# A four-layer kernel with an attention, a mixture, a scan and a second mixture: the scan over the first half of the tokens becomes sixteen weighted sums, and both mixtures and the attention are re-ordered

## The chip, the cores and the metric

The program runs on all 8 cores of one Trainium2 chip. The time is the device time of the slowest core in microseconds (us). Four batches of 1024 tokens are shared out: two cores to a batch, each of which writes 512 tokens. A core of a second half also reads the 512 tokens before its own, since attention and scan carry a state along the tokens; a core of a first half reads zeros there, and a factor `carry` (0 or 1) cuts that state off. All cores run the same instructions.

## The reference, cut to what matters

Every layer is `x = x + layernorm(layer(layernorm(x)))` over 128 features.

```
attention: q,k = elu(.)+1, v;  state = cumsum(k outer v);  o = q . state;  o @ Wo + bo      (16 heads of 8)
mixture 1: softmax over 16 experts, the best 2, hidden 64 each, plus one shared expert of 128
scan:      x = silu(conv4(rmsnorm(x)*w @ in_w) + b);  delta = softplus(x @ Wd1 @ Wd2 + b)
           B, C = x @ WB, x @ WC                                                          (N = 16)
           h[e,n] = exp(delta[e]*A[e,n]) * h[e,n] + delta[e]*x[e]*B[n]                     (256 x 16 states)
           y[e] = sum_n h[e,n]*C[n] + x[e]*D[e];  y = y * silu(skip);  x + y @ out_w
mixture 2: softmax over the best 2 of 8 experts, silu(h1)*h2, hidden 341
```

## The kernel before

The 1024 tokens of a core are 8 tiles of 128, in two groups of 512 (`GROUPS`, `GW`). The second group holds the core's own tokens, the first only feeds the state. Attention (`ATTN`) and the first mixture (`MOE0`, 9 blocks of 128 hidden units per group) run over both groups, the second mixture (`MOE1`, 22 blocks) over the second alone. There is no loop over stages: for each engine a written-out table, `ORDER`, lists its steps, and the step functions wait on semaphores. Each engine works its list strictly in order.

**The scan before.** For each of the 16 states n and each group, TensorE spreads row B[n] over the partitions (`row`, L1547), ScalarE copies it to SBUF (`copy_B`, L902) and forms exp(delta*A) (`decay`, L892, two halves of 128 channels), GpSimd multiplies (delta*x) by B into `mdB` (`input_product`, L661; four of them on VectorE, L1237) and VectorE runs the recurrence with `tensor_tensor_scan` (`scan_step`, L1260). In the first group only the last column is used, as the entry of the second group (tile `kept`). In the second group VectorE multiplies the states (`mh`) by C (`output_product`, L1268, tile `mP`), and TensorE adds the 16 products up in PSUM with an identity (`add_state`, L1556). All operands of the scan lie in SBUF.

**A mixture block before.** Gate and up projections of three fp32r passes each (`split_product`, L1380 to L1384: high times high, low times high, high times low), `silu` on ScalarE (L805), `product` on VectorE (L1161), the routing weight on GpSimd (`weigh`, L632, from a copy of the row by ScalarE, L788), the split into a high part on ScalarE (`high`, L796) and a low part on VectorE (`low`, L1152), and the down projection in three passes. Weights arrive as `raw` and are split into `wsplit`; three slots of three blocks rotate. `raw` of the second mixture shares its memory with `mdB`, so its loads wait for the end of the scan.

**The norms.** `end` (L959 to L974) takes the mean and variance of the layer's result, centres it (L968), scales and adds it to `X`, and takes the next statistics; GpSimd supplies the powers -1/2 (L552). `zm` (L1133) and `zs` (L1172) are the normalised inputs of mixture and scan, made on VectorE.

## Time and profile before

| | |
|---|---|
| time of the runs | 388.17 us median of 3 (387.92 to 388.91) |
| span of the profiled execution, slowest core | 387.4 us; the median of the runs is 0.8 us above it |
| spans of the eight cores | 383.7 to 387.4 us |
| VectorE busy | 332.2 us, 86% |
| TensorE busy | 278.4 us, 72% |
| GpSimd busy | 203.2 us, 52% |
| ScalarE busy | 189.9 us, 49% |
| HBM | 8.27 MB read, 0.26 MB written |

Each instruction belongs to an engine, a line of the code and the tiles that it reads and writes. PE is TensorE, DVE VectorE, ACT ScalarE, POOL GpSimd. An fp32 matmul shows as two records, an fp32r matmul as one. The granted clock (PEclk) is a share of 2.4 GHz.

### The profile page before, as it was taken

How to read it: one execution, taken by the hardware profiler on the slowest of the kernel's cores; microseconds unless marked ns; L12 is line 12 of the kernel's file. 1: busy time of each engine (PE TensorE's matmuls, PEld its weight loads, DVE VectorE, ACT ScalarE, POOL GpSimd, SP SyncE). 2: the span in 40 equal slices, each digit the busy share in tenths (PEclk: the TensorE clock that was granted, in tenths of full speed). 3: DMA queues.
4: the chain of work that ended last, by engine and by line, in shares of the span. 5: the costliest groups of instructions: out<-in, count | busy, mean ns of one | idle time of the engine just before them, and what ended most of it. 6: DMA issues, size and time to landing. Idle time of an engine off the chain costs nothing. (4 is left out here: it accounts for less than half of the span.)

```text
span 387.4 us, 3521 instructions; the slowest of 8 cores (383.7 to 387.4 us)
## 1 busy us (share of the span) xinstructions
PE 278.4 (72%) x901; PEld 153.4 (40%) x901; DVE 332.2 (86%) x493; ACT 189.9 (49%) x365; POOL 203.2 (52%) x162
## 2 busy tenths in 40 slices
PE   4699686798679747663906466676759978998962
PEld 1355354476445313221302122332323555665740
DVE  4298979978878879989999999999995757999973
ACT  2475415594558634681715428453400146776631
POOL 3577751562745194573743764666340555665551
PEclk9699879899989996775657557587787859999995
DMA  6900000000000000000000000000003232020000
GB/s 139 250 19 3 0 0 0 3 1 0 1 2 1 0 2 0 0 0 0 1 0 0 0 0 1 2 0 0 1 1 98 84 95 89 2 65 18 0 0 27
DMA packets 6457, 8.75 MB, mean 23 GB/s; under 512 B 2147, under 2 KB 5027, under 8 KB 6438
## 3 DMA queue, kind: packets, MB, share of 16 engines
q1 hardware_dynamic: 6438, 8.53, 7.8%
q8 instruction: 7, 0.11, 0.1%
q14 instruction: 12, 0.10, 0.1%
HBM read 8.27 MB, written 0.26 MB: 22 GB/s over the span
## 5 line engine op out<-in xcount | busy, mean ns | idle before, releaser
L661 POOL TENSOR_TENSOR mdB<-mdx,ys 128x1024 f32<-128x1024 f32 x28 | 79.9, 2858 | 58.1 <-DVE kept L1260 27.3
L632 POOL TENSOR_TENSOR weighted<-product,cwB 128x512 f32<-128x512 f32 x38 | 52.5, 1390 | 30.7 <-DVE a L1152 14.7
L1547 PE MATMUL PS<-mparts,pickr 128*128 128x512 f32 x48 | 31.7, 718 | 50.6 <-DVE mP L1268 20.1
L892 ACT ACTIVATE mdec<-mdl,aneg 128x512 f32<-128x512 f32 x64 | 43.8, 716 | 40.9 <-DVE mh L1260 21.9
L1260 DVE TENSOR_TENSOR_SCAN kept<-mdec,mdB 128x512 f32<-128x512 f32 x32 | 59.6, 1925 | 1.1 <-POOL mdB L661 1.1
L1260 DVE TENSOR_TENSOR_SCAN mh<-mdec,kept,mdB 128x512 f32<-128x512 f32 x32 | 57.3, 1843 | 0.1
L1304 PE MATMUL PS<-onesb 128*128 128x512 bf16 x141 | 43.7, 462 | 4.2 <-DMA carry<-in_carry 4.2
L1556 PE MATMUL PS<-mP,ident 128*128 128x512 f32 x64 | 41.3, 783 | 7.3 <-DVE mP L1268 7.3
L1152 DVE TENSOR_TENSOR a<-weighted,a 128x512 fp32r<-128x512 f32 x40 | 39.0, 986 | 5.0 <-ACT a L796 4.2
L1380 PE MATMUL PS<-z,wsplit 128*128 128x512 f32 x80 | 37.5, 469 | 4.7 <-DVE product L1161 3.8
L1547 PEld LDWEIGHTS PS<-mparts,pickr 128*128 128x128 f32 x48 | 11.9, 257 | 69.6 <-DVE mP L1268 23.3
L796 ACT ACTIVATE a<-weighted 128x512 fp32r<-128x512 f32 x40 | 25.1, 629 | 17.8 <-POOL weighted L632 16.4
L1384 PE MATMUL PS<-z,wsplit 128*128 128x512 f32 x80 | 32.8, 410 | 0.0
L1381 PE MATMUL PS<-z,wsplit 128*128 128x512 f32 x80 | 32.7, 408 | 0.0
L1161 DVE TENSOR_TENSOR product<-PS,silu 128x512 f32<-128x512 f32 x40 | 27.0, 680 | 3.4 <-POOL weighted L632 1.6
L669 POOL TENSOR_TENSOR wsplit<-raw,wsplit 128x384 fp32r<-128x384 f32 x18 | 17.9, 1000 | 21.3 <-ACT wsplit L757 21.3
L805 ACT ACTIVATE silu<-PS 128x512 f32<-128x512 f32 x40 | 23.6, 592 | 9.2 <-PE PS L1384 5.9
L902 ACT ACTIVATE ys<-PS 128x512 f32<-128x512 f32 x28 | 16.3, 587 | 21.7 <-PE PS L1547 15.4
L1304 PEld LDWEIGHTS PS<-onesb 128*128 128x128 bf16 x141 | 15.3, 115 | 26.5 <-issue 17.3
L757 ACT ACTIVATE wsplit<-raw 128x384 fp32r<-128x384 f32 x31 | 15.7, 516 | 20.1 <-DMA raw<-in_wm 20.1
L1556 PEld LDWEIGHTS PS<-mP,ident 128*128 128x128 f32 x64 | 15.7, 249 | 25.0 <-issue 13.6
L1380 PE MATMUL PS<-a,wsplit 128*128 128x512 f32 x40 | 18.9, 473 | 3.4 <-DVE a L1152 3.3
(184 smaller groups left out, 548.9 us busy)
## 6 DMA issues: line engine op xcount, KB each, us to landing
raw<-in_wm SPq DMA_DIRECT2D x10, 576.0 KB, 6.3
X<-in_x SPq DMA_DIRECT2D x2, 256.0 KB, 4.8
wtaps<-in_taps_wide SPq DMA_DIRECT2D x1, 512.0 KB, 4.3
out_x<-X SPq DMA_DIRECT2D x2, 128.0 KB, 1.8
wqkv<-in_wqkv SPq DMA_DIRECT2D x1, 192.0 KB, 3.9
raw<-in_wm SPq DMA_DIRECT2D x1, 192.0 KB, 3.5
wskip<-in_wskip SPq DMA_DIRECT2D x1, 128.0 KB, 5.2
win<-in_win SPq DMA_DIRECT2D x1, 128.0 KB, 4.9
```

The costliest lines, as they stand in the source:

```text
L632: pool.tensor_tensor(buf["weighted"][:, kk % 2, :], buf["product"][:, kk % PRODUCTS, :], w, ALU.mult)\
L661: pool.tensor_tensor(mdB[:, kk % 3], mdx[:, g], mBs[made(g, n, False) % 2].rearrange("p (o t) -> p o t", o=1) .to_broadcast([P, 2, GW]), A ...
L892: act.activation(mdec[:, kk % DECAYS, h, :], mdl[:, g, h, :], ACT.Exp, scale=aneg[:, h, n:n + 1])\
L1152: dve.tensor_tensor(buf["a"][:, kk % 3, 1, :], buf["weighted"][:, kk % 2, :], buf["a"][:, kk % 3, 0, :].bitcast(F32), ALU.subtract).then_i ...
L1161: dve.tensor_tensor(buf["product"][:, kk % PRODUCTS, :], bank(M_UP[kk % 2]), buf["silu"][:, kk % 2, :], ALU.mult)\
L1260: dve.tensor_tensor_scan(states(g, n, h), mdec[:, kk % DECAYS, h, :], mdB[:, kk % 3, h, :], first, ALU.mult, ALU.add).then_inc(MAM["half_s ...
L1304: mm(bank(k), onesb[:, :], onesb[:, :].rearrange("p (o t) -> p o t", o=1).to_broadcast([P, 4, P]), start=True, stop=True)
L1380: mm(dst, w[0], x[:, 0], start=start, stop=False)
L1381: mm(dst, w[1], x[:, 0], start=False, stop=False)
L1384: return mm(dst, w[0], x[:, 1], start=False, stop=stop)
L1547: return mm(bank(k), pickr[:, j:j + 1].to_broadcast([P, P]), mparts[:, g, :], start=True, stop=True)
L1556: r = mm(bank(S_SUM[h]), ident[:, :], mP[:, n % 2, h, :], start=False, stop=(n == N - 1))
```

## The change

**Scan, first group.** Nothing is scanned over n. Two reversed running sums of delta give, for each token, the delta that is still to come (`suffix_sums`, tile `mlate`). ScalarE forms exp(A * that sum) (`power`), GpSimd (`power_product`, 12 of the states) or VectorE (`weigh_row`, 4 of them) multiplies one factor on, and VectorE multiplies the last factor from PSUM and sums over the tokens in the same instruction (`gather`, `accum_out` into `entry`).

**Scan, second group.** The decay is written to PSUM and read from there by the scan. All 16 input products are GpSimd's, and 5 of the 16 output products too (`ON_POOL`).

**Mixtures.** VectorE applies the routing weight straight from the PSUM row, in place. The down projection of the first mixture and of blocks 0 to 7 of the second is one fp32 matmul from `raw`; blocks 8 to 21 of the second keep three passes, with the low part on GpSimd. A slot of `raw` is reloaded only once its down projections are done. `raw` has its own memory: loads of the second mixture wait for the first mixture instead of the scan.

**Norms.** Centring moves to ScalarE (it copies the result from PSUM in any case), `zm` of the first mixture and `zs` to ScalarE; `zm` of the second mixture stays on VectorE. In the scan's `end` both halves of the tokens go side by side, and the residual is added by TensorE.

**Attention.** The carried state and the tile's own part meet in one PSUM group instead of an addition on VectorE; q, k, v alternate between two banks; tile 0 is loaded and normalised alone; 11 warming matmuls run before the first transpose and 7 after the first projection (9 before), 52 fewer in all. `ORDER` is new throughout.

```diff
+SPLIT_DOWN = ((),
+              (8, 9, 10, 11, 12, 13, 14, 15, 16, 17, 18, 19, 20, 21))
+ON_POOL = (1, 4, 7, 10, 13)
- 'pe': [('warm', 9, 7), ('zT', 0), ('qkv', 0), ('zT', 1), ('zT', 2), ('qT', 0), ('qkv', 1), ('warm', 1, 2),
+        ('warm', 8, 7, 0), ('warm', 2, 7, 0), ('warm', 1, 7, 0), ('zT', 0), ('qkv', 0), ('warm', 7, 7, 0), ('zT', 1),
...
-                    sp.wait_ge(MAM["half_scanned"], 2 * GROUPS * N)
+                    sp.wait_ge(F[0]["block_added"], GROUPS * BLK0)
                 else:
-                    sp.wait_ge(*low_weights(1, PIECE * (c - SLOTS + 1) - 1))
+                    sp.wait_ge(F[1]["low_weights_ready"], PIECE * (c - SLOTS + 1))
+                    sp.wait_ge(F[1]["block_added"], PIECE * (c - SLOTS + 1))
...
+            def power_product(n):
+                pool.tensor_tensor(mdB[:, n % 3], mpow[:, j % DECAYS], mdx[:, 0], ALU.mult)\
+                    .then_inc(MAM["powers_weighed"], 1)
...
+            def low(m, g, k):
+                pool.tensor_tensor(routed_slot(j, 1), buf["hidden"][:, kth(m, g, k) % HIDDEN, :],
+                                   routed_slot(j, 0).bitcast(F32), ALU.subtract).then_inc(low_ready, 1)
...
+            def power(n):
+                    act.activation(power_to, mlate[:, h, 1:GW + 1], ACT.Exp, scale=aneg[:, h, n:n + 1])\
+                       .then_inc(MAM["power_ready"], 1)
+            def decay(n):
+                    if due(n):
+                        act.wait_ge(MAM["half_scanned"], 2 * (n - 1) + h + 1)
+                    act.activation(bank(S_DEC[h]), mdl[:, 1, h, :], ACT.Exp, scale=aneg[:, h, n:n + 1])\
+                       .then_inc(MAM["decay_ready"], 1)
...
-                    for t in n:
-                        r = dve.tensor_scalar(y[:, t % GT, :], y[:, t % GT, :], mvy[:, t % GT, 0:1], None, ALU.subtract)
+                    dve.tensor_scalar(mvn[:, st, n.start:n.stop], mvy[:, a:a + len(n), 0], -1.0, None, ALU.mult)\
+                       .then_inc(s, 1)
...
-                dve.tensor_tensor(buf["a"][:, kk % 3, 1, :], buf["weighted"][:, kk % 2, :],
-                                  buf["a"][:, kk % 3, 0, :].bitcast(F32), ALU.subtract).then_inc(f["low_ready"], 1)
+            def weigh(m, g, k):
+                h = buf["hidden"][:, kk % HIDDEN, :]
+                dve.tensor_tensor(h, bank(M_ROW), h, ALU.mult).then_inc(f["weighted_ready"], 1)
...
+            def suffix_sums():
+                    dve.tensor_tensor_scan(mlate[:, h, 0:GW][:, ::-1], one[:, 0:1].to_broadcast([P, GW]),
+                                           mdl[:, 0, h, :][:, ::-1], 0.0, ALU.mult, ALU.add)\
+                       .then_inc(MAM["suffix_ready"], 1)
+            def gather(n):
+                    dve.scalar_tensor_tensor(mdB[:, n % 3, h, :],
+                                             bank(S_POWER[h] if n in SUMMED else S_B[n % 2]), 1.0, mdB[:, n % 3, h, :],
+                                             ALU.mult, ALU.mult, accum_out=entry[:, h, n:n + 1])\
+                       .then_inc(MAM["half_gathered"], 1)
...
-                    dve.tensor_tensor_scan(states(g, n, h), mdec[:, kk % DECAYS, h, :], mdB[:, kk % 3, h, :], first,
-                                           ALU.mult, ALU.add).then_inc(MAM["half_scanned"], 1)
+                    dve.tensor_tensor_scan(mh[:, n % 3, h, :], bank(S_DEC[h]), mdB[:, kk % 3, h, :],
+                                           entry[:, h, n:n + 1], ALU.mult, ALU.add).then_inc(MAM["half_scanned"], 1)
...
+                else:
+                    mm(bank(M_SUM), raw[:, s, b, 2, :], buf["hidden"][:, kk % HIDDEN, :], start=(k == 0),
+                       stop=(k == B - 1)).then_inc(f["block_added"], 1)
```

VectorE before, over the first group's scan and its passage into the second (kept and mh are the states of the two groups, mdec the decay, mdB the input products, PS is PSUM):

```order
L1237 TENSOR_TENSOR mdB<-mdx,PS 128x1024
L1260 SCALAR_TENSOR_TENSOR kept<-mdec,mdB 128x512 x10
L1237 TENSOR_TENSOR mdB<-mdx,PS 128x1024
L1260 SCALAR_TENSOR_TENSOR kept<-mdec,mdB 128x512 x6
...
L1260 SCALAR_TENSOR_TENSOR kept<-mdec,mdB 128x512 x6
L1260 SCALAR_TENSOR_TENSOR mh<-mdec,kept,mdB 128x512 x2
L1268 TENSOR_TENSOR mP<-mh,PS 128x1024
L1260 SCALAR_TENSOR_TENSOR mh<-mdec,kept,mdB 128x512 x2
```

VectorE after, at the same place (mlate is the running sum from behind, entry the summed state):

```order
L1374 SCALAR_TENSOR_TENSOR mlate<-one,mdl 128x512 x2
L1401 TENSOR_TENSOR mdB<-PS,mdx 128x1024
L1388 SCALAR_TENSOR_TENSOR mdB,entry<-PS,mdB 128x512 x6
L1401 TENSOR_TENSOR mdB<-PS,mdx 128x1024
L1388 SCALAR_TENSOR_TENSOR mdB,entry<-PS,mdB 128x512 x6
...
L1388 SCALAR_TENSOR_TENSOR mdB,entry<-PS,mdB 128x512 x2
L1416 SCALAR_TENSOR_TENSOR mh<-PS,entry,mdB 128x512 x2
L1427 TENSOR_TENSOR mP<-mh,PS 128x1024
L1416 SCALAR_TENSOR_TENSOR mh<-PS,entry,mdB 128x512 x6
```

The 32 scans of the first group have given way to 32 multiply-and-sum instructions that read PSUM, and the scans of the second group read PSUM where they read mdec.

TensorE before, in the second mixture (a is the split product, z the split input):

```order
L1441 MATMUL PS<-cwT,pickmb 128x512
L1380 MATMUL PS<-a,wsplit 128x512
L1381 MATMUL PS<-a,wsplit 128x512
L1384 MATMUL PS<-a,wsplit 128x512
L1380 MATMUL PS<-a,wsplit 128x512
```

TensorE after, in the same mixture, where the down projections of blocks 6, 7 and 8 stand one behind the other (hidden is the weighted product):

```order
L1551 MATMUL PS<-z,wsplit 128x512
L1632 MATMUL PS<-hidden,raw 128x512 x2
L1627 MATMUL PS<-routed_parts,third_plane 128x512
L1628 MATMUL PS<-routed_parts,third_plane 128x512
L1630 MATMUL PS<-routed_parts,third_plane 128x512
L1609 MATMUL PS<-cwT,mixed 128x512
```

Down projections of blocks 6 and 7 are one fp32 matmul each, that of block 8 is still three passes, of other tiles.

## Rows read from the trace of the kernel before

**Rows 1.** The page: busy time by engine, and the chain that ended last.

```profile
PE 278.4 (72%) x901; PEld 153.4 (40%) x901; DVE 332.2 (86%) x493; ACT 189.9 (49%) x365; POOL 203.2 (52%) x162
DVE 22%; PE 8%; issue 7%; POOL 3%; ACT 1%; POOLq 0%; DVEq 0%; ACTq 0%
```

**Rows 2.** Stretches: length; busy PE, PEld, DVE, ACT, POOL; PEclk, DMA, GB/s.

```profile
0.00:61.50 61.50, 46.01 (x165) 24.51 (x165) 43.85 (x102) 27.78 (x87) 34.73 (x39) 0.89 0.26 65
61.50:148.00 86.50, 66.61 (x268) 41.57 (x268) 73.21 (x175) 50.23 (x85) 43.69 (x51) 0.94 0.00 1
148.00:220.50 72.50, 43.26 (x96) 17.30 (x95) 71.15 (x45) 36.25 (x56) 39.52 (x13) 0.66 0.00 0
220.50:299.00 78.50, 52.03 (x94) 23.17 (x94) 74.89 (x48) 30.42 (x48) 38.47 (x14) 0.69 0.03 8
299.00:323.40 24.40, 20.22 (x82) 12.59 (x80) 17.70 (x56) 8.14 (x17) 12.92 (x18) 0.76 0.28 98
323.40:378.60 55.20, 48.85 (x196) 33.69 (x196) 47.81 (x56) 35.64 (x69) 32.02 (x23) 0.99 0.08 26
378.60:387.40 8.80, 1.37 (x4) 0.58 (x4) 3.63 (x16) 1.42 (x4) 1.88 (x4) 0.50 0.10 30
```

**Rows 3.** Single lines: duration min/median/max in ns, first and last start.

```profile
L1260 DVE TENSOR_TENSOR_SCAN kept<-mdec,mdB x32: 1190/1204/3387, 148.0 to 217.1; 128x512 f32<-128x512 f32 x32
L1260 DVE TENSOR_TENSOR_SCAN mh<-mdec,kept,mdB x32: 1251/1264/3389, 220.5 to 293.1; 128x512 f32<-128x512 f32 x32
L661 POOL TENSOR_TENSOR mdB<-mdx,ys x28: 2338/3078/3345, 141.7 to 282.7; 128x1024 f32<-128x1024 f32 x28
L892 ACT ACTIVATE mdec<-mdl,aneg x64: 704/718/724, 137.5 to 280.7; 128x512 f32<-128x512 f32 x64
```

**Rows 4.** Groups by line: busy us, mean ns; idle before, releaser.

```profile
L1152 DVE TENSOR_TENSOR a<-weighted,a 128x512 fp32r<-128x512 f32 x40 | 39.0, 986 | 5.0 <-ACT a L796 4.2
L1161 DVE TENSOR_TENSOR product<-PS,silu 128x512 f32<-128x512 f32 x40 | 27.0, 680 | 3.4 <-POOL weighted L632 1.6 <-ACT silu L805 1.0 <-PE PS L1384 0.7
L1133 DVE TENSOR_SCALAR zm<-X,MV,RS 128x128 f32<-128x128 f32 x12 | 7.5, 676 | 0.4 <-POOL RS L552 0.4
L1172 DVE TENSOR_SCALAR zs<-X,mr 128x128 f32<-128x128 f32 x8 | 7.2, 959 | 2.8 <-POOL mr L586 2.8
L968 DVE TENSOR_SCALAR ys<-ys,mvy 128x128 f32<-128x128 f32 x24 | 5.7, 290 | 0.3
L949 DVE BATCH_NORM_AGGREGATE MV<-bnx 128x2 f32<-128x6 f32 x28 | 2.8, 159 | 0.3
L692 ACT ACT_TABLE_LOAD x10 | 12.8, 1283 | 0.9 <-PEq L1660 0.7
```

**Rows 5.** Timeline of VectorE and GpSimd: start us, us, instruction.

```profile
225.07 1.22 DVE L1268 TENSOR_TENSOR mP<-mh,PS 128x1024 f32<-128x1024 f32 x1
225.21 2.35 POOL L661 TENSOR_TENSOR mdB<-mdx,ys 128x1024 f32<-128x1024 f32 x1 [1.25 <-DVE mh L1260]
```

**Rows 6.** Timeline of VectorE in the attention.

```profile
11.92 0.42 DVE L1012 SCALAR_TENSOR_TENSOR aphi<-PS,aex 128x256 f32<-128x256 f32 x1 [3.92 <-ACT aex L741]
40.14 3.55 DVE L974 SCALAR_TENSOR_TENSOR X<-ys,rsy,X 128x128 f32<-128x128 f32 x4
61.27 0.29 DVE L1041 TENSOR_TENSOR ao<-PS,ared 128x128 f32<-128x128 f32 x1
```

**Rows 7.** TensorE: two timeline rows, and a step of the chain.

```profile
24.91 1.88 PE L1315 MATMUL PS<-akv,tri 128*128 128x512 f32 x4
26.63 0.27 PE L1329 MATMUL PS<-ident,aphi 128*128 128x128 f32 x1
324.07 0.24 PE PS L1381
```

**Rows 8.** A stretch of the scan: length, PE busy, PEclk, DMA, GB/s.

```profile
285.00:290.00 5.00, 1.80 (x4) 0.81 0.00 0
```

**Rows 9.** The page: loads of mixture weights, KB each, us to landing.

```profile
raw<-in_wm SPq DMA_DIRECT2D x10, 576.0 KB, 6.3
```

1138 lines of the change are left out of this document (644 added, 494 removed), and 15 rows, old and new, of the table ORDER.

## The prediction

> **What bounds the kernel now.** I read the busy line first [rows 1], then the table by stretches [rows 2], then single lines. VectorE is busy 86% of the span and heads the chain. By stretches it is the bound in the scans: 71.2 of 72.5 us in the first group's, 74.9 of 78.5 in the second's. In the first mixture (61.5 to 148) VectorE has 73.2 and TensorE 66.6 of 86.5 us; in the second mixture TensorE leads with 48.9 of 55.2.
>
> Why the scans are slow stands in [rows 3]. A half scan takes 1.20 us at its median and up to 3.39; the difference, 2.2, is about one GpSimd product (2.34 at the least, 3.08 at the median). Both engines read two SBUF tensors there and take turns. The output product, also VectorE's, takes one operand from PSUM and runs its 1.22 us right beside a GpSimd product of 2.35 [rows 5]. `low` (two SBUF inputs) averages 986 ns, `product` (one from PSUM) 680 for the same 512 columns [rows 4]. So an operand moved to PSUM frees both engines.
>
> I go by seven stretches A to G, those of [rows 2], against the profiled span of 387.4 us; the median of the runs is 0.8 above it.
>
> **A, to the last output of the attention (61.5 us).** The first feature comes at 11.92 [rows 6]. Loading and normalising tile 0 alone, with no wait for the bias parts, I estimate at 2.4 us (between 1 and 4: no row shows a load of one tile). VectorE loses the first `zm`, 3 to 4 us beside GpSimd's products (the mean of a tile is 676 ns, the first four ran slower; I take 3), four centrings (4 x 0.29 = 1.2), and eight additions of the carried state (8 x 0.29 = 2.3 [rows 6]). Together 8.9. Were TensorE the bound behind it (46.0 of 61.5 us busy) half would be lost, 4.5; I take **52.5, 9 less**.
>
> **B, to the first scan (86.5 us).** VectorE drops 18 `low` (18 x 0.99 = 17.7) and `zs` (7.2), and gains 16 `weigh` from PSUM (16 x 0.68 = 10.9) and two running sums (2 x 1.20 = 2.4): 73.2 - 17.7 - 7.2 + 10.9 + 2.4 = 61.6. TensorE: an fp32 record repeats every (26.63 - 24.91) / 4 = 0.43 us, an fp32r pass every 0.24 [rows 7]; a down projection goes from 3 x 0.24 = 0.72 to 2 x 0.43 = 0.86. That is 18 x 0.14 = 2.5 more, 69.1. ScalarE's `high` and row copies and GpSimd's weighing were on the way of every block and go. So TensorE bounds it: between 69 and, if its stalls stay as they are, 80. **70.5, 16 less.** The cover of VectorE is thin, 9 us.
>
> **C, first group's sum (72.5 us).** Three engines:
> VectorE: 32 gathers at 0.68 (a product with one PSUM input) = 21.8; reading out the sum costs between nothing and an instruction of the shortest kind, 0.16 [rows 4], at most 5.1, and I count it in full; four row products of 1.22; the second group's preparation, nine half-width instructions, 9 x 0.68 = 6.1. Sum 37.9.
> ScalarE: 32 powers x 0.72 = 23.0 [rows 3], some 14 activations of 512 columns for the preparation and copies (14 x 0.72 = 10.1), two table loads (2.6 [rows 4]), a weight split: about 37.
> GpSimd: 12 products x 2.34 = 28.1, now hardly disturbed.
> VectorE's queue and ScalarE's are equally long and pass each other half products all the time, so I add 3; the last gather then waits for a power and a product, and the first scan for an input product of 2.34 behind the last weighing. **43, 29.5 less.** Lower end 38, upper end 52 (if every gather took 0.28 more).
>
> **D, second group's scan, to the gate (78.5 us).** VectorE: 32 x 1.20 + 12 x 1.22 = 53. GpSimd: 21 x 2.34 = 49. ScalarE: 32 x 0.72 and 21 copies, under 40. The decay of a half needs the half scan before it and has one bank, 1.20 + 0.72 = 1.9 < 2.4, so it hides. TensorE is what I think decides: per state two rows and two fp32 matmuls, 6 records. The clock in this scan is 0.81 of full where it is up [rows 8], so a record is 0.43 / 0.81 = 0.53 us, 3.2 per state, 51 for 16, and 4.2 for the diagonal and the skip projection; its first product comes 3.6 after the first scan. **59.5, 19 less**; at the mean clock of 0.69 [rows 2] it would be 68.
>
> **E, gate to the weights of mixture 2 (24.4 us).** Two halves side by side hide one wait for a power, four centrings (1.2) and two additions go; zm and routing stay. **20.4, 4 less** (2 to 6).
>
> **F, second mixture (55.2 us).** Blocks 4 to 21: 18 x 6 x 0.24 = 25.9; 8 downs of 0.86 and 14 of 0.72 = 17.0; rows 12 x 0.24 and changes of operand, 4: 47, where before it was 48.9 busy. New is the wait of a load for the down projections: from down(3c-7) to block(3c) TensorE has 8 us of work, and load (6.3 [rows 9]), two splits on each of two engines and their queues need 8.5 to 9.5. I count 5 for this and for the start. Three passes gain nothing against before, which had them. **52.5, 2.7 less.**
>
> **G, the end (8.8 us).** Statistics straight from PSUM and both halves interleaved: **7.3, 1.5 less.**
>
> Sum: 9 + 16 + 29.5 + 19 + 4 + 2.7 + 1.5 = 81.7. 387.4 - 81.7 = 305.7, and 306.5 as a median.
>
> **The rule that speaks against it.** The trace of before has no instruction that also sums, so my 0.16 is a bound from a row. The Trainium skill, "VectorE: DVE Perf Modes", section "Two Vector instructions with no wait between them", says that an operation which also writes out its accumulator is two instructions, the main one and the read of the accumulator. By it my upper end of 5.1 in C stands, without it C would be no shorter than ScalarE's 37 allows.
>
> **Rivals.**
> (1) TensorE cold in D. Before, the scan's mean clock is 0.66 and 0.69 [rows 2], and of the warming matmuls between the states none is left; C gives TensorE only 16 rows and the convolution. At 0.66, D is 96 records x 0.43 / 0.66 = 62.5, plus 5.2 and 3.6: 71.3. That is 11.8 more, **318**. For it: idle TensorE falls to 0.50 (the last stretch of [rows 2]). Against it: without pauses it climbs to 0.81, and here it hardly pauses. The skill's "TensorE: Matmul & The Clock Gate", section "A second HAM failure mode: psum-queue depth-cycling", says that short idles between groups of matmuls can make the clock swing; by it this rival's place is the wait for each mP.
> (2) Loads bound F: were each of five late pieces late by 2 us more, **316.5**.
> (3) Better: B falls to VectorE's 61.6 plus 4 and C to 38. 5 + 5 less, **296.5**. For it: the busy time of TensorE counts the overlapping ends of its matmuls as work.
> (4) Slower than before: reading or summing from PSUM is slow for VectorE. The 64 instructions of gather and scan would have to cost 81.7 / 64 = 1.28 us more each, a doubling, to come out even; at 1.5 more it is 306.5 + 96 = **402**. Against it: `product`, `mP` and 986 against 680 ns.
> That the change does not do what it says: the scans of the first group are really gone from VectorE's list, so only durations are open.
>
> **The numbers.** Forecast 0.57, (1) 0.20, (2) 0.09, (3) 0.12, (4) 0.02. Its own range adds the choices in A (4.5), B (9.5) and C (9) upwards, not all at once, and 8 downwards; the range of eight in ten is **294 to 328**, past (1) to (3), which add to one another. About 0.3% is what can be told from no change here. Faster 0.97: all but (4) and a rest. Within 0.3%: 0.01. Slower 0.02.
>
> **What would show it.** The gather at 0.68 to 0.72 us with its read-out; scans in D near 1.2 us with a maximum under 1.5, and GpSimd's products near 2.34; C near 43 us with ScalarE and VectorE both above 85% busy; PEclk in D at 0.8 and TensorE without long waits; the first scan of the second group near 166 us. Wrong would be: scans above 2 us beside GpSimd products, VectorE waiting for ScalarE's decay in each state, ScalarE's splits waiting for loads in F by more than 5 us in all, or B above 80.

## The result: 279.4 us, 28% less, and 27 us less than forecast

| | before | after |
|---|---|---|
| median of five runs | 388.17 us (387.92 to 389.57) | 279.36 us (277.98 to 286.11) |
| ratio | 1 | 0.717 (95%: 0.715 to 0.719) |
| forecast | | 306.5 us (294 to 328) |

In some executions pairs of neighbouring cores (0 and 1, 2 and 3, 4 and 5, or 6 and 7) show a granted clock of 0.81 from the second half on and take about 9 us longer; the profiled execution of after has two such pairs (2 and 3, 6 and 7), so all readings below are of other cores unless the text says otherwise; of after it is core 1, with a span of 275.3 us.

The stretches of core 1, cut as A to G are (the same events as in [rows 2]); columns as there:

```profile
0.00:46.20 46.20, 40.59 (x166) 22.26 (x167) 33.83 (x80) 25.25 (x80) 30.76 (x42) 1.00 0.33 86
46.20:113.60 67.40, 63.63 (x253) 37.16 (x251) 56.35 (x167) 39.92 (x83) 15.85 (x24) 1.00 0.11 27
113.60:152.40 38.80, 25.20 (x44) 10.27 (x44) 30.55 (x78) 33.93 (x55) 30.41 (x13) 0.68 0.00 1
152.40:204.20 51.80, 42.47 (x100) 19.73 (x100) 51.43 (x46) 35.52 (x63) 50.82 (x27) 0.91 0.00 0
204.20:222.30 18.10, 17.37 (x94) 11.34 (x93) 12.49 (x53) 7.54 (x15) 6.23 (x12) 1.00 0.00 1
222.30:268.50 46.20, 45.61 (x182) 31.36 (x180) 27.23 (x42) 26.25 (x61) 33.39 (x42) 1.00 0.18 56
268.50:275.30 6.80, 0.83 (x5) 0.40 (x4) 2.95 (x14) 1.91 (x6) 1.75 (x4) 0.68 0.14 40
```

| | before | forecast | measured | forecast minus measured |
|---|---|---|---|---|
| A attention | 61.5 | 52.5 | 46.2 | 6.3 |
| B first mixture, to the scans | 86.5 | 70.5 | 67.4 | 3.1 |
| C first group | 72.5 | 43 | 38.8 | 4.2 |
| D second group's scan | 78.5 | 59.5 | 51.8 | 7.7 |
| E | 24.4 | 20.4 | 18.1 | 2.3 |
| F second mixture | 55.2 | 52.5 | 46.2 | 6.3 |
| G | 8.8 | 7.3 | 6.8 | 0.5 |

Every stretch errs the same way, 30.4 us in spans. Some 3 us of these are due to the choice of the core: core 1 is 4.1 us under the median of the runs, where the core of before that the forecast started from was 0.8 under it. The signs were all right and the places of the large gains too; what failed is how each stretch was sized. The scans and the products came out as forecast. Single lines of after, core 1 (duration min/median/max in ns, first and last start), against [rows 3]:

```profile
L1416 DVE TENSOR_TENSOR_SCAN mh<-PS,entry,mdB x32: 1253/1257/1282, 152.4 to 200.7; 128x512 f32<-128x512 f32 x32
L684 POOL TENSOR_TENSOR mdB<-mdx,ys x16: 2348/2363/2384, 150.0 to 195.3; 128x1024 f32<-128x1024 f32 x16
L1388 DVE SCALAR_TENSOR_TENSOR mdB<-PS,mdB x32: 681/687/693, 114.7 to 150.4; 128x512 f32<-128x512 f32 x32
L1388 DVE DVE_READ_ACCUMULATOR mdB<-PS,mdB x32: 81/84/86, 115.4 to 151.1; 128x1 f32 x32
L672 POOL TENSOR_TENSOR mdB<-mpow,mdx x12: 2351/2356/2375, 116.5 to 146.2; 128x1024 f32<-128x1024 f32 x12
```

The longest scan is 1.28 us, where it was 3.39, and a GpSimd product takes 2.36 where its median was 3.08. The sum's read-out is an instruction of its own, of 0.084 us. The Trainium skill, "VectorE: DVE Perf Modes", section "Two Vector instructions with no wait between them", says that it is one, and the row agrees. I had counted 0.16 for it, one behind the other.

On the page of the profile, whose core is 3, VectorE is down from 332 us to 215 and TensorE leads the chain that ended last with 41% of the span, where it had 8% [rows 1]. Core 3 is one of those at 0.81; the last line is the same chain on core 1:

```profile
PE 251.1 (88%) x834; PEld 142.6 (50%) x834; DVE 215.1 (76%) x474; ACT 170.3 (60%) x360; POOL 169.1 (60%) x163
PE 41%; ACT 11%; DVE 8%; issue 5%; POOL 3%; POOLq 0%; ACTq 0%; DVEq 0%
PE 28%; DVE 15%; ACT 9%; issue 8%; POOL 8%; POOLq 0%; DVEq 0%; ACTq 0%
```

### The profile page after: what moved, and what is told of

The parts are those of the page before. It is cut to its first block, busy times and chain, and to the rows that moved or that the text cites. A ratio compares the mean times of both kernels' runs of the same rounds, so it can differ in the third digit from the quotient of the medians.

```text
span 284.3 us, 3328 instructions; the slowest of 8 cores (273.0 to 284.3 us)
## 1 busy us (share of the span) xinstructions
PE 251.1 (88%) x834; PEld 142.6 (50%) x834; DVE 215.1 (76%) x474; ACT 170.3 (60%) x360; POOL 169.1 (60%) x163
## 3 DMA queue, kind: packets, MB, share of 16 engines
q1 hardware_dynamic: 6454, 8.53, 10.9%
## 4 chain that ended last, share of the span: by engine, by line
PE 41%; ACT 11%; DVE 8%; issue 5%; POOL 3%; POOLq 0%; ACTq 0%; DVEq 0%
PE PS L1741 8%; PE PS L1632 5%; DVE mh L1416 5%; PE PS L1547 4%; PE PS L1551 4%; PE PS L1548 4%; ACT mpow L994 4%; PE PS L1471 3%; PE PS L1731 2%; ACT L736 2%; PE PS L1609 2%; PE PS L1630 1%; POOL mdB L672 1%; ACT PS L994 1%; PE PS L1627 1%
## 5 line engine op out<-in xcount | busy, mean ns | idle before, releaser
L865 ACT ACTIVATE silu<-PS 128x512 f32<-128x512 f32 x40 | 23.6, 596 | 28.3 <-PE PS L1551 28.2
L1291 DVE TENSOR_TENSOR hidden<-PS,silu 128x512 f32<-128x512 f32 x40 | 27.3, 686 | 16.8 <-PE PS L1551 7.5
L1416 DVE TENSOR_TENSOR_SCAN mh<-PS,entry,mdB 128x512 f32<-128x512 f32 x32 | 38.4, 1261 | 1.2 <-POOL mdB L684 1.2
L684 POOL TENSOR_TENSOR mdB<-mdx,ys 128x1024 f32<-128x1024 f32 x16 | 37.4, 2363 | 2.0 <-DVE mdx L1367 1.4
L1300 DVE TENSOR_TENSOR hidden<-PS,hidden 128x512 f32<-128x512 f32 x38 | 25.8, 688 | 13.7 <-PE PS L1609 13.4
L672 POOL TENSOR_TENSOR mdB<-mpow,mdx 128x1024 f32<-128x1024 f32 x12 | 28.0, 2363 | 6.1 <-ACT mpow L994 5.9
L1006 ACT ACTIVATE PS<-mdl,aneg 128x512 f32<-128x512 f32 x32 | 21.8, 690 | 10.2 <-DVE mh L1416 10.1
L1731 PEld LDWEIGHTS PS<-mparts,pickr 128*128 128x128 f32 x48 | 11.1, 245 | 33.5 <-DVE mdB L1388 17.1
L1632 PE MATMUL PS<-hidden,raw 128*128 128x512 f32 x52 | 26.9, 626 | 0.0
L1471 PE MATMUL PS<-onesb 128*128 128x512 bf16 x89 | 24.0, 432 | 1.6 <-DVE bias L1126 1.6
L1388 DVE SCALAR_TENSOR_TENSOR mdB<-PS,mdB 128x512 f32<-128x512 f32 x32 | 20.5, 688 | 5.9 <-POOL mdB L672 5.7
L705 POOL TENSOR_TENSOR wsplit<-raw,wsplit 128x256 fp32r<-128x256 f32 x31 | 22.2, 730 | 0.1
```

The lines of the kernel that those rows point to most:

```text
L672: pool.tensor_tensor(mdB[:, n % 3], mpow[:, j % DECAYS], mdx[:, 0], ALU.mult)\
L684: pool.tensor_tensor(mdB[:, kk % 3], mdx[:, 1], mBs[n % 2].rearrange("p (o t) -> p o t", o=1).to_broadcast([P, 2, GW]), ALU.mult).then_inc ...
L1291: dve.tensor_tensor(buf["hidden"][:, kk % HIDDEN, :], bank(M_UP[kk % 2]), buf["silu"][:, kk % 2, :], ALU.mult)\
L1300: dve.tensor_tensor(h, bank(M_ROW), h, ALU.mult).then_inc(f["weighted_ready"], 1)
L1416: dve.tensor_tensor_scan(mh[:, n % 3, h, :], bank(S_DEC[h]), mdB[:, kk % 3, h, :], entry[:, h, n:n + 1], ALU.mult, ALU.add).then_inc(MAM[" ...
L1471: mm(bank(k), onesb[:, :], onesb[:, :].rearrange("p (o t) -> p o t", o=1).to_broadcast([P, 4, P]), start=True, stop=True)
```

## The experiments

All are edits of the changed kernel. `after_again` is the changed kernel itself, as the measure for these stretches:

> The changed kernel once more, as the measure for the runs of the same call: 278 to 279.5 us, from the start to the running sums 112.3 to 114 us by core.

277.69 us, just under what was expected, ratio 0.717 (0.711 to 0.723). A and B together take 112.2 to 113.8 us by core (I write AB), C 37.7 to 38.8, D 53.1 (from here on D ends with the last gate, 1.3 us after the first), E 17.1, F 45.9. AB scatters with the start: the first feature comes at 8.9 to 9.8 us here, and in other runs at 10.9 on one core or more. From the last feature of the attention to the end of AB all eight cores take 74.7 or 74.8 us, so this distance measures an edit of B best.

### D: what bounds the second group's scan

**Half of TensorE's sum taken out.**

```diff
-                    for h in range(2):
+                    for h in ((0, 1) if n == ADDED[-2] else (0,)):
                         r = mm(bank(S_SUM[h]), ident[:, :], mP[:, weighed_slot(n), h, :], start=False,
```

> The sum over the states keeps only the first half of the channels (the second half is summed for one state alone), so that part of the output is left out: TensorE has 14 fp32 matmuls fewer between the first scan and the gate, 28 records. In the changed kernel this stretch takes 53.1 us on an undisturbed core. Theory V (VectorE bounds it: 32 scans x 1.257 + 10 products x 1.21 + 2 x 0.68 = 53.7, TensorE has slack): within 1 us of 53.1. Theory T (the step of the prediction: TensorE bounds it): 28 x 0.43 = 12 of VectorE's cover gone at most, 41 to 47 us if TensorE alone decided, and VectorE's floor of 53 could not stand.

D on core 2 (length, busy PE, PEld, DVE, ACT, POOL, PEclk):

```profile
150.20:203.30 53.10, 34.70 (x79) 16.32 (x79) 52.73 (x47) 35.67 (x63) 52.05 (x28) 0.86 0.00 0
```

28 records fewer and not 0.1 us gained: TensorE is not the bound. It is 53.8 to 53.9 on four of the others. Cores 0 and 1, held at 0.81 in this run, take 53.1 as well, where the unaltered kernel takes 54.5 on such cores: there TensorE did cost 1.4 us. Theory T is out for the cores that are not held.

**VectorE's and GpSimd's products made shorter.**

```diff
-                    dve.tensor_tensor(mP[:, weighed_slot(n), hs[0]:hs[1]], mh[:, n % 3, hs[0]:hs[1]],
+                    dve.tensor_tensor(mP[:, weighed_slot(n), hs[0]:hs[1], 0:w], mh[:, n % 3, hs[0]:hs[1], 0:w],
...
-                pool.tensor_tensor(mdB[:, kk % 3], mdx[:, 1],
+                pool.tensor_tensor(mdB[:, kk % 3, :, 0:GW // 2], mdx[:, 1, :, 0:GW // 2],
```

(`w` is 128 of the 512 tokens; TensorE reads those 128 four times, so that its work stays, which the diff does not show.)

> The output products of VectorE (but the last) are made on 128 of the 512 tokens and the input products of GpSimd on 256 of 512, the rest of those values is left out or stale; TensorE's work is unchanged. In the stretch from the first scan to the gate VectorE falls from 52.7 to about 32 x 1.257 + 10 x 0.35 + 1.4 = 45, GpSimd from 52 to 16 x 1.2 + 5 x 2.36 = 31. Theory V (VectorE bounds it): 53.1 becomes 45 to 47.5, and TensorE's pauses for the output products vanish. Theory T (TensorE bounds it): stays at 51 or more.

D on core 0 (clock up to 1.00) and on core 6 (up to 0.81):

```profile
150.80:198.90 48.10, 44.66 (x108) 20.65 (x109) 45.17 (x47) 35.58 (x63) 36.10 (x28) 0.92 0.00 0
149.60:201.80 52.20, 50.28 (x107) 23.80 (x108) 45.35 (x47) 35.58 (x63) 36.09 (x28) 0.77 0.00 0
```

5.0 us shorter, a little over the range of theory V (45 to 47.5); VectorE (45.2 of 48.1) and TensorE (44.7) are now equally near. The edit lightens VectorE and GpSimd at once, so it shows that the two held D and not which of them; in the changed kernel both are busy all but a few us of it. On core 6 the stretch takes 52.2, and TensorE is busy 50.3 of it. So my 96 records x 0.53 = 51 was a good figure for a core that is held at 0.81; the 4.2 and 3.6 did not come on top, for on such a core of the unaltered kernel all 106 records are 49.9 us of busy time, and the stretch takes 54.6 to the last gate and 53.0 to the first. On the others TensorE's work fits into 48 us. Core 3 of after, D and F:

```profile
151.40:206.00 54.60, 49.92 (x106) 23.50 (x106) 52.81 (x47) 35.52 (x63) 52.02 (x28) 0.76 0.00 0
225.50:277.50 52.00, 51.55 (x178) 36.32 (x177) 27.01 (x41) 26.25 (x61) 33.38 (x42) 0.81 0.16 50
```

Where did 0.81 come from? From [rows 8], of the slowest core of before. The same microsecond of the scan of before on core 4, then on core 1:

```profile
290.00:291.00 1.00, 0.14 (x1) 0.14 (x2) 1.00 (x2) 0.00 (x0) 0.00 (x0) 0.81 0.00 0
290.00:291.00 1.00, 0.00 (x0) 0.00 (x0) 1.00 (x2) 0.00 (x0) 0.00 (x0) 1.00 0.00 0
```

Core 4 reads 0.81 and core 1 reads 1.00 (and 0.50 at times, on both). I had looked at one core. These cores come in pairs: between 280 and 285 us cores 4 and 5 of before both read 0.81, and in the executions of the changed kernel and its edits the cores with a mean clock under 0.87 are always whole pairs.

**The 37 warming matmuls ahead of C taken out.**

```diff
-        ('warm', 2, 7, 2), ('warm', 3, 7, 2), ('warm', 32, 7, 2), 
```

> The 37 warming matmuls ahead of the scans are taken out; nothing else. Theory V: the sum over the first group (38.8 us) loses nothing where TensorE has 25 of 38.8 us to do, and the second group's scan stays at 53 to 55, since TensorE climbs back from 0.50 on its own, as it does about 10 us into that scan now. The rival of the prediction (TensorE cold there: 96 records x 0.43 / 0.5 = 83 at the lower level throughout): that stretch at 60 us or more. If TensorE at the lower level holds up the convolution (8 fp32 matmuls), the sum is longer by up to 5 us.

279.86 us. On core 4 the stretch C, then the first 10 us of D, then the next 10:

```profile
112.60:152.20 39.60, 25.66 (x44) 10.62 (x44) 30.44 (x77) 34.44 (x55) 30.48 (x13) 0.63 0.00 0
152.20:162.00 9.80, 7.33 (x11) 3.42 (x11) 9.75 (x9) 7.10 (x14) 9.43 (x5) 0.51 0.01 2
162.00:172.00 10.00, 8.72 (x22) 3.69 (x20) 10.00 (x9) 6.73 (x11) 9.81 (x5) 1.00 0.00 0
```

D stays at 53.1 to 53.2, C is 1.9 us longer on core 4 (39.3 to 40.6 by core). Rival (1), a cold TensorE in D, holds for the first 10 us alone on this core, and costs nothing there: at the lower level (0.51, 1.2 GHz) TensorE is busy 7.3 and VectorE 9.75 of 9.8 us, and then the clock reads 1.00. With the warming matmuls the first 10 us read 0.53 (core 1 of after), so these did not warm D either.

**The decay in SBUF again.**

```diff
-                    act.activation(bank(S_DEC[h]), mdl[:, 1, h, :], ACT.Exp, scale=aneg[:, h, n:n + 1])\
+                    act.activation(mpow[:, n % DECAYS, h, :], mdl[:, 1, h, :], ACT.Exp, scale=aneg[:, h, n:n + 1])\
...
-                    dve.tensor_tensor_scan(mh[:, n % 3, h, :], bank(S_DEC[h]), mdB[:, kk % 3, h, :],
+                    dve.tensor_tensor_scan(mh[:, n % 3, h, :], mpow[:, n % DECAYS, h, :], mdB[:, kk % 3, h, :],
```

(Two waits that this needs are not shown; one puts the copies of the first down weights of the second mixture behind the scans.)

> The decays of the second group's scan are written to SBUF and no longer to PSUM, with the same waits, so that each scan again reads two SBUF tensors beside GpSimd's products. Theory P (the operand in PSUM is what the change gains there): scans beside a product wait for it, up to 3.4 us for one as before, the mean above 1.8, GpSimd's products near 3, and the stretch from the first scan to the gate goes from 53.1 to 70 to 78 us, the whole time from 279 to 296 to 304. Theory W (most of the gain is that waits of other engines went): under 60 us, under 287 in all.

318.66 us, D 88.8 to 90.4: 36.8 us on core 4 for the place of one operand, 12 more than the worst I expected. Core 4, the scans and the input products:

```profile
L1417 DVE TENSOR_TENSOR_SCAN mh<-mpow,entry,mdB x32: 1252/2404/3380, 150.0 to 232.9; 128x512 f32<-128x512 f32 x32
L684 POOL TENSOR_TENSOR mdB<-mdx,ys x16: 2356/3259/3289, 147.6 to 221.3; 128x1024 f32<-128x1024 f32 x16
150.00:239.90 89.90, 53.96 (x105) 24.78 (x106) 87.72 (x47) 36.54 (x63) 69.02 (x28) 0.74 0.00 0
```

The median scan is 2.40 where PSUM gives 1.26, and VectorE is busy 87.7 of 89.9 us: the time lies inside its instructions. It is worse than before the change (78.5). I take it that this is because GpSimd now has all 16 input products and five output products, so that fewer scans run without one beside them: the median scan of before was 1.26 [rows 3]. The Trainium skill, "SBUF — State Buffer", section "Who interferes with whom", says that a VectorE instruction with two SBUF inputs contends with a GpSimd instruction that reads SBUF, and that one with a single SBUF input does not; by it these are the two kernels, and the rows agree: 2404 and 3259 ns against 1257 and 2363.

### C: the first group's sum

**Half of the powers short** (`w = GW // 4 if h else GW` columns of each), and **the sum left out** (`accum_out` dropped):

> The powers of the first group's second half of channels are computed for 128 of 512 tokens, the rest stale: 16 activations go from 0.70 to about 0.28 us, 6.7 us of ScalarE's 33.9 in this stretch, which takes 37.7 to 38.8 us from the running sums to the first scan. Theory A (ScalarE's powers bound it): 31 to 33.5 us. Theory G (GpSimd's twelve products, 28.1 us, with a fixed start and end bound it): 36 us or more.

> The 32 gathers multiply but leave out the sum, and the carried state is zero: VectorE has no read-out of the accumulator, 32 x 0.084 = 2.7 us less. Theory A or G (ScalarE or GpSimd bounds the sum of the first group): that stretch stays within 0.7 of 37.7 to 38.8 us. Theory D (VectorE's queue bounds it, as the prediction's 37.9 us of it said): 35 to 36 us. The gather itself stays at 0.69 if the sum costs nothing inside the instruction.

C on core 4 with short powers, and with the changed kernel as it is:

```profile
112.00:148.60 36.60, 23.59 (x44) 9.65 (x44) 30.31 (x77) 28.93 (x55) 30.34 (x13) 0.72 0.00 1
112.20:150.00 37.80, 23.65 (x44) 9.65 (x44) 30.54 (x79) 33.90 (x55) 30.39 (x14) 0.70 0.00 1
```

Five us less for ScalarE bring 1.2, which is what theory G had (GpSimd's products with a fixed start and end); ScalarE's powers do not bound C.

Without the sum C is 37.7 to 38.7, no change. But this run took away less than it was meant to. Here are two gathers of the changed kernel, then two without the sum, then C without the sum (core 4 each; the first lines are start us, us, instruction):

```profile
113.39 0.69 DVE L1388 SCALAR_TENSOR_TENSOR mdB<-PS,mdB 128x512 f32<-128x512 f32 x1
114.00 0.08 DVE L1388 DVE_READ_ACCUMULATOR mdB<-PS,mdB 128x1 f32 x1
114.00 0.69 DVE L1388 SCALAR_TENSOR_TENSOR mdB<-PS,mdB 128x512 f32<-128x512 f32 x1
114.62 0.08 DVE L1388 DVE_READ_ACCUMULATOR mdB<-PS,mdB 128x1 f32 x1
113.86 1.29 DVE L1389 SCALAR_TENSOR_TENSOR mdB<-PS,mdB 128x512 f32<-128x512 f32 x2
112.70:150.40 37.70, 23.36 (x44) 9.55 (x44) 30.05 (x47) 33.85 (x55) 30.39 (x14) 0.72 0.00 1
```

The read-out and the next gather start at the same time, so the read-out is hidden: a pair takes 1.31 us with the sum and 1.29 without, and VectorE's busy time in C falls by 0.5 us (30.54 to 30.05) and not by the 2.7 that 32 x 0.084 give. The sum is all but free. Whether VectorE bounds C this run cannot tell; that VectorE sits idle for some 7 of the 37.8 us speaks against it. GpSimd's sum I tried to shorten next.

**One product less for GpSimd, and delta earlier** (`n_faster`), then **delta earlier alone** (`n_earlier_delta`):

```diff
-SUMMED = (0, 3, 6, 9)
+SUMMED = (0, 3, 6, 9, 12)
...
-        ('gather', 13), ('sprep', 1, 10), ('gather', 14), ('sprep', 1, 11), ('gather', 15), ('scan', 0), ('output', 0),
+        ('gather', 13), ('sprep', 1, 10), ('sprep', 1, 11), ('gather', 14), ('gather', 15), ('scan', 0), ('output', 0),
```

> Two edits of the first group's sum: state 12 goes to VectorE's row products too (GpSimd one product of 2.36 us less, VectorE one of 1.21 more), and the second group's delta and delta times x are made ahead of the gather of state 14 in place of behind it. In the changed kernel the stretch from the running sums to the first scan takes 37.7 us. Theory G (GpSimd's chain of products bounds it, and the first input product waits 1.4 us for delta times x): 34.5 to 36.5 us, 276 to 277.5 in all. Theory D (VectorE's queue takes back what GpSimd gives): 37 to 39 us, no gain.

> Only the order on VectorE is changed: the second group's delta and delta times x stand ahead of the gather of state 14. Theory G (the first input product of GpSimd waited 1.4 us for delta times x): the stretch from the running sums to the first scan is 0.8 to 1.4 us shorter than 37.7, 276.5 to 277.5 in all. Theory R (the two gathers that now come behind are as late, and the scan waits for them): within 0.3 us. That n_faster lost 5.5 us would then be due to state 12 (the spreading of C waits for the last gather from the powers' banks), or else this run shows the loss.

Both lose. `n_faster` has 282.59 us (ratio 0.7285, 0.7235 to 0.7335), C 43.1 to 43.8; `n_earlier_delta` has 281.13 us, C 40.4 to 41.5. Neither theory of the second had this loss. What the second waits for, on core 4 (who, for whom, us in total, times, longest):

```profile
PE PS L1731 <- DVE mdB L1388: 14.5, 10, 5.3
ACT ys L1015 <- PE PS L1731: 5.3, 1, 5.3
POOL mdB L684 <- ACT ys L1015: 4.0, 1, 4.0
```

The row B[0] of the second group goes into the bank that the gather of state 14 reads. So gather 14, row, copy, input product and scan are one chain, and what is put ahead of gather 14 on VectorE delays the first scan; the 1.4 us that GpSimd waited for delta in the changed kernel were free. In `n_faster` GpSimd waits longer for powers too; its row, and then that of the changed kernel, each on core 4 over C:

```profile
POOL mdB L672 <- ACT mpow L994: 11.5, 5, 3.7
POOL mdB L672 <- ACT mpow L994: 5.9, 3, 2.9
```

By the code the power of state 12 now needs the PSUM banks that the gather of state 9 frees, and the powers behind it wait in ScalarE's list; that this is how the time is lost is argued, not tried. Measured is that the order alone costs 2.6 us and state 12 on top of it some 3. So a product less for GpSimd came with a longer wait for powers, and whether GpSimd's own sum bounds C stays open: it is busy 30.4 of 37.8 us and waits 5.9 for powers.

### A and B: the largest error

**Two passes in the blocks of the first mixture.**

```diff
-                mm(dst, w[1], x[:, 0], start=False, stop=False)
+                if not short:
+                    mm(dst, w[1], x[:, 0], start=False, stop=False)
```

> The first mixture's blocks leave out one of their three passes (low part of the weights by high part of the input), so their products are less precise: TensorE has 18 x 2 x 0.235 = 8.5 us less to do. From the start to the running sums over delta the changed kernel takes 112.3 to 113.6 us. Theory T (TensorE bounds this part, and its record lengths add up to what it takes): 104.5 to 106.5 us. Theory C (a chain through ScalarE and VectorE decides, silu, product, weigh): 110 us or more.

AB 109.8 to 111.5 on seven cores (114.0 on the one whose first feature came at 10.9); from the last feature to the end it is 72.8 to 73.0 where it was 74.7, 1.8 us shorter on every core. The 36 passes are 8.5 us by the 0.235 between two passes, and TensorE's busy time in AB falls by 5.0 (103.8 to 98.8 on core 4). TensorE's row for B shows 63.6 of 67.4 us busy, and yet this much less of its work moves the end by 1.8. The prediction's "So TensorE bounds it" is refuted. A chain through several engines, in which TensorE is one link, is what the next two runs point to.

**The weighing through SBUF, on GpSimd.**

```diff
+                act.activation(mrow[:, r % 2, :], bank(M_ROW), ACT.Copy).then_inc(row_copied, 1)
...
+                pool.tensor_tensor(h, mrow[:, r % 2, :], h, ALU.mult).then_inc(f["weighted_ready"], 1)
...
-                dve.tensor_tensor(h, bank(M_ROW), h, ALU.mult).then_inc(f["weighted_ready"], 1)
```

> In the first mixture the rows of the routing weights are copied to SBUF by ScalarE and the hidden blocks are weighed by GpSimd from two SBUF tensors, as before the change; VectorE loses 16 weighings of 0.69 us. From the start to the running sums the changed kernel takes 112.3 to 113.6 us; silu to silu is 2.84 us there and was 3.49 before. Theory C (the row taken from PSUM cuts a chain of three engines, and that is what the prediction missed by going by TensorE): 118 to 124 us. Theory V (VectorE's load decided, not the chain): 113.5 or less, since VectorE has 11 us less to do.

302.2 us; AB 127.9 to 132.2, 17 us longer (from the last feature 89.5 to 93.5). From 0 to the end of AB on core 4, and the longest of the new waits:

```profile
0.00:130.40 130.40, 112.34 (x417) 62.69 (x417) 84.45 (x229) 73.96 (x178) 66.58 (x82) 0.95 0.17 45
POOL hidden L680 <- ACT mrow L846: 13.7, 6, 6.0
```

VectorE is busy 5.7 us less (84.5 against 33.8 + 56.4) and no engine is over 87% busy; the block goes to two more engines on its way, and everyone waits.

**The down projection in three passes again, in the first mixture.**

```diff
-SPLIT_DOWN = ((),
+SPLIT_DOWN = ((0, 1, 2, 3, 4, 5, 6, 7, 8),
```

> The down projections of the first mixture are three passes again, with the high part made by ScalarE (0.63 us each) and the low part by GpSimd (1.29 us each, on VectorE before the change). From the start to the running sums the changed kernel takes 112.2 to 113.8 us. Theory T (the prediction's pricing, TensorE alone: 3 x 0.235 against 0.86): 18 x 0.15 = 2.7 us shorter, 110 us. Theory C (each block's way from silu to the sum goes through two more engines): 4 to 12 us longer, and silu to silu above 3.1 us.

316.12 us, AB 148.0 to 151.3: 36 us longer, three times the upper end of theory C. The low part is GpSimd's here (1.29 us), while it was VectorE's before the change (0.99 [rows 4]). Core 4:

```profile
0.00:148.70 148.70, 118.07 (x435) 67.31 (x435) 93.49 (x245) 76.05 (x189) 72.85 (x93) 0.90 0.14 39
POOL routed_parts L677 <- ACT routed_parts L787: 29.4, 9, 7.0
```

On the busy rows every engine grows (TensorE by 14 us, partly at a clock of 0.90), and the waits for the split parts are new. I put the new steps into the lists by hand, and the changed kernel's lists were made without them, so I take 36 and 17 for upper estimates of what these two changes brought, and they cannot be added up.

**The smaller edits of A and B:**

```diff
-            return 2 if i in (1, 3, 5) else 1
+            return 1
```

> All eight projections of the attention go to one PSUM bank again, as in the kernel before, so that each waits until the query of the one ahead has been copied out; the steps around them are put in the order this needs. In the changed kernel the last feature starts at 38.8 us (46.4 before) and the first activation of the first mixture at 46.9 (60.6 before). Theory O (the second bank and what could be put ahead because of it made the attention shorter than the prediction's 9 us): last feature at 42 to 46, running sums end 3 to 7 us later than 113.3, all in all 282.5 to 286. Theory N (VectorE's and GpSimd's removed work did it): within 1 us of 279.4.

(The diff leaves out the steps that were put in another order for it, and one wait.) AB 114.5 to 115.4 on six cores, some 2.2 us longer, a little under theory O's range. Two cores, whose first feature came 1.4 us later, had 119.7; in the other runs cores with such a start and two banks had 114.5 to 115.9, so there the one bank cost some 4 to 5 us, within the range. The last feature on core 4, this run and the changed kernel:

```profile
L1157 DVE SCALAR_TENSOR_TENSOR aphi<-PS,aex x8: 418/425/426, 9.2 to 40.1; 128x256 f32<-128x256 f32 x8
L1157 DVE SCALAR_TENSOR_TENSOR aphi<-PS,aex x8: 414/420/425, 8.9 to 37.5; 128x256 f32<-128x256 f32 x8
```

The 18 warming matmuls at the start taken out (`('warm', 8, 7, 0)`, `('warm', 2, 7, 0)`, `('warm', 1, 7, 0)`, `('warm', 7, 7, 0)`):

> The 18 warming matmuls at the start are left out. The granted clock of the attention was 0.89 before the change and is 1.00 after it. Theory W (the clock is a part of what the prediction missed there): the clock is 0.50 in the first 10 us or more, and the running sums end 2 to 5 us later than 113.3. Theory N (the chain of tile after tile through four engines hides it): within 0.7 us, whatever the clock.

AB 114.7 to 116.3, 2.4 us longer: the first feature comes 1.2 us later at the median (10.3 to 11.0), and the seven tiles behind it take 1.2 more. The granted clock reads 1.00 in the first 24 us, with the matmuls and without. The row of the first 12 us without them, then the first projection of q, k and v without them and with them (core 4 each; start us, us):

```profile
0.00:12.00 12.00, 4.33 (x8) 1.60 (x8) 5.99 (x21) 3.57 (x9) 5.15 (x18) 1.00 0.64 150
8.17 1.65 PE L1529 MATMUL PS<-wqkv,azT 128*128 128x384 f32 x2
6.95 0.91 PE L1529 MATMUL PS<-wqkv,azT 128*128 128x384 f32 x2
```

The same two records take 1.65 us instead of 0.91, and so does the second projection; from the third on, at 17.7, it is 0.81 us, as it is at last with the warming too. 1.65 is twice the 0.81 us of later, as the lower of the clock's two levels (1.2 GHz) would give. So the lengths of the matmuls bear theory W out, TensorE at its lower level in the first two tiles, where the record of the granted clock does not show it. On core 4 the bias matmuls (1.64 for 0.91 us), the projection and the transpose ahead of them (0.48 for 0.33) are together 1.6 of the 2.0 us by which the first feature is late. Before the change the second projection took 1.5 us on cores 1 and 4.

The normalising `zs` back on VectorE:

> The normalising ahead of the scan goes back to VectorE (two times four instructions with two per-partition numbers, 0.96 us each on average before) from ScalarE (0.48 each). Theory Z (it is on the chain for both groups, as the prediction's minus 7.2 of VectorE's work had it): the running sums 2 to 5 us later than 113.3. Theory F (without GpSimd's products beside them the instructions take 0.3 us each and are as good there as on ScalarE): within 1 us.

```profile
L1309 DVE TENSOR_SCALAR zs<-X,mr x8: 334/336/340, 83.9 to 112.8; 128x128 f32<-128x128 f32 x8
```

AB 115.4 on core 4, with the same first feature: 3.2 us longer. From the last feature to the end it is 78.0 on two cores and 79.3 to 79.7 on the other six, where it was 74.7: 3.3 to 5.0 us. One instruction takes 0.34, not the 0.96 of [rows 4], so this is 8 x 0.34 = 2.7 us of work, and the end moves by more than that. Theory Z holds.

### E and F

> The normalising ahead of the second mixture goes from VectorE (4 instructions) to ScalarE (4 activations with scale and bias) with one small product on VectorE ahead of it. From the gate to the last transpose of the weights the changed kernel takes 17.1 us, a chain with no other work in it. Theory L (a chain of latencies: the extra product, one more engine change and 0.48 against 0.25 us for a tile): 0.6 to 1.2 us longer, 280 to 280.6. Theory Z (hidden): within 0.3 us.

E is 17.0 or 17.1 on all eight cores, and the other stretches are as they were: the place of this normalising makes no difference. Theory Z holds.

**fp32 down projections throughout the second mixture** (`SPLIT_DOWN = ((), ())`, with its `high` and `low` steps removed), and **every late piece of weights loaded twice**:

> The down projections of blocks 8 to 21 of the second mixture are single fp32 matmuls again instead of three passes, and their splitting on ScalarE and GpSimd falls away. Theory T (TensorE bounds this mixture: 14 x (0.86 - 3 x 0.235) = 2.2 us more): 46 becomes 48.2, 281.5 in all, a ratio of 1.008. Theory K (the lighter ScalarE and GpSimd give as much back): within 0.5 us of 46.

> In the second mixture each of the five late pieces of weights is loaded twice, one load behind the other, so that it lands some 6 us later; nothing else. In the changed kernel this mixture, from the weights' transposes to the last down projection, takes 45.9 us on an undisturbed core, TensorE busy 45.5 of it. The prediction counted 5 us of waits for loads there and found none of them. Theory L (the loads have no slack, they just fit): each piece adds most of its 6 us, 65 to 76 us in this stretch, 299 to 310 in all. Theory S (the loads have slack of several us each): under 55, under 288 in all.

```diff
+                    sp.dma_start(raw[:, c % SLOTS, 0:n], A[f"wm{m}"][:, PIECE * c:PIECE * c + n]).then_inc(s_late, 16)
+                    sp.wait_ge(s_late, late[0])
```

F with fp32 throughout, then F with double loads, and what its ScalarE waited for the loads; core 1 each:

```profile
221.90:268.60 46.70, 46.70 (x164) 28.90 (x162) 26.97 (x41) 15.67 (x33) 10.00 (x14) 1.00 0.18 55
220.30:271.40 51.10, 46.77 (x178) 30.78 (x177) 26.81 (x41) 26.03 (x61) 33.40 (x42) 1.00 0.34 101
ACT third_plane L816 <- DMA raw<-in_wm: 11.3, 5, 4.3
```

fp32 costs 0.8 us here (46.7 on seven cores, 46.8 on one), not 2.2: TensorE is now busy without a gap. The three passes are worth those 0.8. The double loads cost 4.8 to 8.1 us on six cores, and theory L is out. But a second load was not some 6 us more. Late loads of 576 KB, with the median from issue to landing, in before (core 4, from 300 us), after (core 1, from 225) and this run (core 1):

```profile
raw<-in_wm SPq DMA_DIRECT2D x4, 576.0 KB, 3.9
raw<-in_wm SPq DMA_DIRECT2D x4, 576.0 KB, 4.4
raw<-in_wm SPq DMA_DIRECT2D x8, 576.0 KB, 3.7
```

The 6.3 of [rows 9] is the median over all ten loads, six of which are issued three at a time and land one after the other (after 7.7, 8.7 and 9.8 us at the start of before). A late piece came 3.7 us later in this run (the last, smaller one 2.4), 17.2 in all, and 4.8 to 8.1 of these reached the end. By this I estimate the slack of a piece at some 2 us. In the changed kernel ScalarE waits 1.7 us in all for these loads, and TensorE not for them.

## Why the prediction was wrong, point by point

- **A, "52.5, 9 less"**: 46.2. The first feature (9.3, I had 9.5) was right, and VectorE's removed work nearly (7.1 us by the rows of before, I had 6.5). The second bank of the projections (2.2) and the warming (2.4 for all 18 matmuls, of which before had 9) were in none of my terms. Nor was the addition of the result to `X`, whose four instructions take 1.4 us where they took 3.8 (L974 before, L1113 after); it has no run of its own. The step that failed is the count of VectorE's removed instructions alone, in a stretch that is a chain through four engines.
- **B, "TensorE bounds it ... 70.5"**: 67.4, closest of the large ones, for the wrong reason. The sum of TensorE (69.1) started from the busy time of [rows 2], at a clock of 0.94, and 63.6 are busy now; with 36 passes less B moves by 1.8. Rival (3) named this ("counts the overlapping ends as work") and had 65.6; I gave it 0.12. The price of the down projection, "18 x 0.14 = 2.5 more", was for a swap that is worth up to 36 us the other way by `b_split_down`: it takes a copy, a subtraction and two hand-overs out of every block's way.
- **C, "43"**: 38.8. VectorE 37.9 forecast, 30.6 busy; ScalarE 37 against 33.9; GpSimd's twelve products 28.1 against 28.3. Taking the largest sum and adding 3 was too much. The failed term is VectorE's: its instructions last 35.6 us one by one (the read-outs 2.7, I had 5.1), and 5 us of this is overlap of neighbours, above all of a read-out with the next gather. ScalarE's powers do not bound C; which link does is not shown.
- **D, "TensorE is what I think decides ... 59.5"**: 51.8. VectorE's 53 and GpSimd's 49 were in the text, and 51.4 and 50.8 are busy now. The failed step is the choice of TensorE as the bound, through the record of 0.53 us, taken from a core held at 0.81, with 4.2 and 3.6 added (the terms give 58.8, the 59.5 has 0.7 more). At 1.00 the same 96 records are 96 x 0.43 = 41 us, and TensorE is busy 42.5. That "the decay hides" was right: the scans waited 1.2 us in all, for GpSimd.
- **E, "20.4"**: 18.1. The clock was 0.76 in the row that I started from [rows 2], but that was not it: core 1 of before had 1.00 there and needed 24.2 all the same. The failed term is VectorE's time, which I counted as removed instructions alone. It is busy 12.5 us now where it had 17.7 [rows 2]; two additions to `X` take 0.6 us where they took 1.35, and the second pair of `zm` 0.60 where it took 1.69 to 1.71. That this is because GpSimd splits no weights beside them any more has no run of its own. In the changed kernel the clock does count: core 3, held at 0.81, needs 19.5 for what core 1 does in 17.1 (from the last gate). E of before on core 1:

```profile
299.20:323.40 24.20, 16.46 (x85) 9.96 (x85) 18.91 (x56) 8.03 (x17) 12.84 (x18) 1.00 0.34 114
```

- **F, "47 and 5 for loads and the start, 52.5"**: 46.2. TensorE's 47 was 45.6; the 5 is the term that failed. I put the load at 6.3 us, a median that holds the loads issued together, and a late one takes 3.9 in before and 4.4 in after; with it the load and its splits fit into TensorE's 8 us, and ScalarE waits 1.7 us in all. (47 and 5 are 52, the 52.5 has half a us more.)
- **G, "7.3"**: 6.8, right.
- **Rivals.** (1) is refuted by the 0.91 of D and by `d_cold`, (2) by the 1.7 us of waits; `f_double_loads` shows that the loads have some slack. (4), VectorE slow on PSUM, by 687 and 1257 ns. (3) pointed the right way and was itself 17 us too long: its 5 for B and 5 for C were even a little more than was due (3.1 and 4.2), and A, D, E and F were not in it.
- **What would show it**: gather 0.69, scans 1.26 with a maximum of 1.28, GpSimd 2.36, as written; gather and read-out together are 0.77 by their lengths, above the 0.72, and 0.61 by the distance from one gather to the next. "C with ScalarE and VectorE both above 85% busy" failed for VectorE: 33.9 and 30.6 of 38.8 are 87% and 79%. PEclk at 0.8 in D failed: 0.91 over the stretch. The second group's first scan came at 152.4, not at 166.

In A and E terms were missing. Beneath B, C, D and F is one habit: the busiest engine's sum, then something on top for waits. Each addition was a few us and all had the same sign, and the range allowed for 12.5 us below the forecast in all.

## What to carry to other kernels

Price a removed instruction twice: by its engine's sum, and by the hand-overs that it takes out of the way from one block to the next. In the first mixture the second was worth many times the first, and to cut a busy engine's work (36 passes of TensorE) brought 1.8 us. Before a clock is taken from a row, read the same row on a core of another pair, and hold the length of one matmul against it. Before a duration is taken from a median over many issues, look at those that stand where the question is. And where one bound is picked, the additions for waits need a row that shows the wait; added in every stretch they sum to a bias.
